# Wide attention: shares turned in the value banks, another order of maxima and turns at projections, first spread in the main block

### What does this kernel compute?

```python
# X: (1024, 128) of one batch; Wq, Wk, Wv: (128, 16 * 64)
q, k, v = X @ Wq, X @ Wk, X @ Wv              # split into 16 heads of 64
p = softmax(q @ k.T * 64 ** -0.5)             # (1024, 1024) for each head
out = concat(p @ v) @ Wpost
```

### What does the change do?

It does four things. (1) The shares are no longer a fill: they are transposed behind the last step of their group's value products into the unused quarter of banks 4 to 7, and ScalarE copies them in `keep_raw`. (2) Keys and values of the next pair are projected after units 8 and 12 of a pair instead of 7 and 13, and a projection that is the next fill is issued ahead of the value products of the same iteration. (3) Around a projection VectorE turns the unit before it at once and takes two maxima in a row behind that. (4) The spread of the first pair's values is issued at the start of the main block.

```diff
-    SHARED_AT = 2
-    MADE_AT = {4: 0, 7: 1, 13: 2}
+    MADE_AT = {4: 0, 8: 1, 12: 2}
...
-        if u % GROUP == SHARED_AT and u >= GROUP:
-            fills.append(("shares", u // GROUP - 1))
-    fills.append(("shares", GROUPS - 1))
...
@@ block ahead of the main one, SyncE
-                    for done in ("vc", "k"):
-                        sp.wait_ge(S[done], 1)
+                    sp.wait_ge(S["k"], 1)
                     given.load_pair(sp, slice(2, 3), 0, S["third"])
-                    spread_values(sp, bufs[0], S["spread_0"])
@@ main block, SyncE
+                    spread_values(sp, bufs[0], S["spread_0"])
                     for e in range(1, PAIRS):
@@ weigh
                         if step == STEPS - 1:
-                            ins.then_inc(S["pv"], 1)
+                            shares(m)

                     def shares(m):
-                        first = banks(("shares", m)).start
-                        wait_drained(place["shares", m])
                         pe.wait_ge(S["wide"], m + 1)
                         for t in range(GT):
-                            ins = pe.transpose(k.bank[:, first, P * t:P * t + P], wide[:, 2 * t:2 * t + 2, :].rearrange("p a b -> p (a b)"), k.ident[:, :])
-                        ins.then_inc(S["shared"], 1)
+                            ins = pe.transpose(k.bank[:, 4 + t, P:2 * P], wide[:, 2 * t:2 * t + 2, :].rearrange("p a b -> p (a b)"), k.ident[:, :])
+                        ins.then_inc(S["pv"], 1)
@@ TensorE's loop over the units
                         while at <= place["unit", min(u + AHEAD, U) - 1]:
                             fill(at)
                             at += 1
+                        if at < len(fills) and fills[at][0] == "make":
+                            fill(at)
+                            at += 1
                         m, step = divmod(u - GROUP - LAG, GROUP)
                         if m >= 0 and step % 2 == 0:
                             weigh(m, step // 2)
-                    fill(at)
@@ VectorE's loop
+                    ahead = [u for u in range(U) if fills[place["unit", u] - 1][0] == "make"]
                     for u in range(U):
                         greatest(u)
-                        if u:
+                        if u and u not in ahead:
                             turn(u - 1)
+                        if u + 1 in ahead:
+                            turn(u)
@@ ScalarE
                     def keep_share(m):
-                        act.wait_ge(S["shared"], m + 1)
                         if m:
                             act.wait_ge(S["o"], m)
-                        act.copy(share[:, :, :].rearrange("p a b -> p (a b)"), k.bank[:, banks(("shares", m)).start, :]).then_inc(S["share"], 1)
+                        act.copy(share[:, :, :], k.bank[:, 4:8, P:2 * P]).then_inc(S["share"], 1)

                     def keep_raw(m):
                         act.wait_ge(S["pv"], m + 1)
+                        keep_share(m)
                         act.copy(outputs(m), k.bank[:, 4:8, 0:P].rearrange("p r (t q) -> p r t q", q=32)).then_inc(S["raw"], 1)
```

More of the change, by code:

```diff
@@ L1517, in wide_attention @@
             "q", "k", "v", "qc", "kc", "vc", "swapped_0", "swapped_1", "spread_0", "spread_1", "third", "loaded_0", "loaded_1", "gelu", "mm", "s",
-            "made", "kept", "scores", "top", "exp", "turned", "pv", "recip", "wide", "shared", "share", "raw", "o")}
+            "made", "kept", "scores", "top", "exp", "turned", "pv", "recip", "wide", "share", "raw", "o")}
         with ExitStack() as actx:
@@ L1636, in wait_drained @@
                         kind, n = fills[i - 2]
-                        pe.wait_ge(S[{"unit": "exp", "make": "kept", "shares": "share"}[kind]], n + 1)
+                        pe.wait_ge(S[{"unit": "exp", "make": "kept"}[kind]], n + 1)
                     def scores(u):
@@ L1665, in fill @@
                         kind, n = fills[i]
-                        {"unit": scores, "make": make, "shares": shares}[kind](n)
+                        {"unit": scores, "make": make}[kind](n)
                     def weigh(m, step):
@@ L1773, in _ @@
                             continue
[L1774 to L1778, removed]
                         exponent(n)
@@ L1783, in _ @@
                             keep_raw(n // GROUP - 2)
-                    keep_raw(GROUPS - 1)
+                    for m in (GROUPS - 2, GROUPS - 1):
+                        keep_raw(m)
                 @block.gpsimd
@@ L1797, in spread @@
                         if m:
-                            pool.wait_ge(S["shared"], m)
+                            pool.wait_ge(S["pv"], m)
                         pool.tensor_copy(wide[:, :, :], total[:, m % 2, :].unsqueeze(2).to_broadcast([P, GROUP, DH])).then_inc(S["wide"], 1)
```

### What did one profiled run look like?

The page is one execution under the profiler, slowest core; times in us unless marked ns, Lnnn a source line. Parts: engine busy times, 40 slices in busy tenths (PEclk is TensorE's granted clock), DMA queues, the critical chain, the costliest instruction groups (busy, mean ns, idle before and its releaser), DMA issues. The chain is left out here.

```text
span 1687.3 us, 42235 instructions; the slowest of 8 cores (1664.2 to 1687.3 us)
## 1 busy us (share of the span) xinstructions
PE 1358.5 (81%) x18146; PEld 808.6 (48%) x18146; DVE 1078.4 (64%) x1505; ACT 705.8 (42%) x1231; POOL 243.2 (14%) x216
## 2 busy tenths in 40 slices
PE   7999899664888888886578777879789788788785
PEld 3445389541555555455232642642463464365354
DVE  4824466435888887892847637637657666665663
ACT  4433355313555455542424324325345344354343
POOL 0001203300000100001004204203102201211210
PEclk9989999858999999999879899889899899899888
DMA  8001046113332321223004103103102201301300
GB/s 238 1 1 56 30 127 174 47 39 77 70 70 58 70 58 39 54 54 108 21 6 98 40 24 87 40 13 84 54 14 60 72 2 43 94 2 36 95 2 17
DMA packets 78987, 95.90 MB, mean 57 GB/s; under 512 B 11008, under 2 KB 65040, under 8 KB 77392
## 3 DMA queue, kind: packets, MB, share of 16 engines
q1 hardware_dynamic: 76432, 84.91, 19.0%
q0 software_dynamic: 2368, 8.29, 1.7%
HBM read 48.34 MB, written 5.24 MB: 32 GB/s over the span
## 5 line engine op out<-in xcount | busy, mean ns | idle before, releaser
L1712 DVE TENSOR_REDUCE l2a_top<-banks 128x1 f32<-128x1024 f32 x128 | 153.8, 1202 | 64.4 <-PE banks L1649 57.7
L1649 PE MATMUL banks<-l2a_k,l2a_q 64*128 64x512 f32 x512 | 139.6, 643 | 54.4 <-ACT s_branch L1748 26.9
L1681 PEld LDWEIGHTS banks<-l2a_pt,l2a_v 32*64 32x64 f32 x8192 | 121.0, 131 | 60.5 <-issue 60.5
L1681 PE MATMUL banks<-l2a_pt,l2a_v 32*64 32x128 f32 x8192 | 138.5, 276 | 11.4 <-issue 11.4
L1748 ACT ACTIVATE g_branch<-banks,l2a_top 128x1024 f32<-128x1024 f32 x64 | 71.3, 1115 | 98.5 <-DVE l2a_top L1712 98.5
L1748 ACT ACTIVATE s_branch<-banks,l2a_top 128x1024 f32<-128x1024 f32 x64 | 71.3, 1114 | 76.1 <-DVE l2a_top L1712 76.1
L1649 PEld LDWEIGHTS banks<-l2a_k,l2a_q 64*128 64x128 f32 x512 | 42.4, 188 | 112.8 <-ACT s_branch L1748 49.7
L2644 PE MATMUL banks<-l3f_sh,l3f_wq 128*128 128x448 f32 (+6 forms) x192 | 84.4, 522 | 13.6 <-PEq L2795 6.4
L2633 PE MATMUL banks<-l3f_sq,l3f_heads 128*16 128x448 f32 (+6 forms) x192 | 79.0, 495 | 9.3 <-ACT l3f_sq L2614 9.3
L1935 PE MATMUL banks<-l3a_k,l3a_q 128*128 128x512 f32 x128 | 73.2, 702 | 14.7 <-PEq L2594 14.7
L2691 POOL TENSOR_TENSOR l3f_k<-l3f_k,l3f_part 128x480 f32<-128x480 f32 (+5 forms) x48 | 50.2, 1047 | 237.5 <-DVE l3f_part L2716 237.5
(11 more groups left out here) (430 smaller groups left out, 2819.4 us busy)
## 6 DMA issues: line engine op xcount, KB each, us to landing
l2a_v<-l2a_ot SPq DMA_DIRECT2D x128, 128.0 KB, 3.2
l3f_wq<-in_l3f_wqk SPq DMA_DIRECT2D x7, 1024.0 KB, 4.9
moe_ew<-in_moe_experts SPq DMA_DIRECT2D x16, 386.0 KB, 5.1
l2a_q<-l2a_q SPq DMA_DIRECT2D x16, 256.0 KB, 3.7
l3f_wv<-in_l3f_wv SPq DMA_DIRECT2D x7, 512.0 KB, 5.6
l3f_wo<-in_l3f_wo SPq DMA_DIRECT2D x7, 512.0 KB, 3.7
l3f_rot<-l3f_straight SPq DMA_DIRECT2D x32, 112.0 KB, 2.3
l3f_rot<-l3f_straight SPq DMA_DIRECT2D x32, 104.0 KB, 2.2
```

The costliest lines, as they stand in the source:

```text
L1649: ins = pe.matmul(k.bank[:, first + c, :], b.q[r, h ^ c, P * qi:P * qi + P], b.k[r, h, :], start=True, stop=True)
L1681: ins = pe.matmul(k.bank[DH * h:DH * h + DH, 4 + r, 0:P], b.v[rows, n, DH * h:DH * h + DH], pt[rows, m % 2, h, n, :, :].rearrange("p a b - ...
L1712: dve.tensor_reduce(top[:, u % 4:u % 4 + 1], both(banks(("unit", u))), AX.X, ALU.max, negate=True).then_inc(S["top"], 1)
```

### How fast was the old version?

| | before |
|---|---|
| time, median of 3 runs | 1694.5 us (1688.3 to 1780.68) |
| the profiled execution | 1689.06 us |
| its span, slowest core | 1687.3 us (cores: 1664.2 to 1687.3) |
| PE busy | 1358.5 us (81%) |
| DVE busy | 1078.4 us (64%) |
| ACT busy | 705.8 us (42%) |
| POOL busy | 243.2 us (14%) |
| DVE maxima, L1712, x128 | 153.8 us busy, 64.4 us idle ahead of them |
| PE scores, L1649, x512 | 139.6 us busy, 54.4 us idle ahead of them |

### What was predicted before the run?

The prediction took VectorE's loop in the main block, a maximum (1.2 us) and a turn (1.23 us) for each of 128 units, as the bound. Its terms, -9 -8.5 -3 +19, made about -1.5 us: likeliest 1687 us, range 1672 to 1698.

### Did it help?

The kernel now needs 0.54% more time.

| | before | after |
|---|---|---|
| time, median of 17 runs each | 1693.11 us (lowest 1686.66) | 1701.63 us (lowest 1696.17) |
| ratio, 95% interval | | 1.0054 (1.0035 to 1.0073) |
| the profiled execution and its span | 1689.06, 1687.3 us | 1702.94, 1701.2 us |
| first projection to first scores, median of 8 cores | 20.2 us | 10.3 us |
| the stage: first scores of the main block to the next block's first transpose, median of 8 cores | 392.3 us | 412.9 us |

The kernel became slower by 0.54%, some 9 us. The last two rows come from the timelines of the eight cores of each profiled execution and place it: the stage starts 9.9 us earlier and then takes 20.6 us longer, +11 in all.

The account below looks back on a forecast made before the run.

Parts of the forecast that it names:

- start: Start of the main block: moving the first pair's spread, 11.3 us on SyncE, lets first scores start 8 to 9 us earlier.
- shares: Score-bank ring in the main block: 15 inner share fills leave it, each having cost 0.2 or 1.32 us; about 9 us gained.
- first pair: First pair of heads: no value products stand behind two of its projections, so 3 us come back.
- projections: 21 projections ahead of value products: 0.9 us for queries, 1.4 keys, 0.75 values; 3 us a pair, 18 to 19 in all.
- the chain: From a maximum's end to the next-but-one: exponential 1.28, projection 2.0, value products 2.0, scores 1.2, together 6.5 us.
- The other end that was named: Main block: the new order covers the projections after all, 1655 us; faster by over 2% was given 0.04.
- The slow end: Main block: keys' and values' delays also push following value products, some 2 us more per projection, 1730 us; slower was given 0.02.

### Why was the prediction wrong?

The prediction was 1687 us, within 1672 to 1698, as the sum of four terms: start -8.5, shares -9, first pair -3, projections +19. The kernel before took 1693.11 us and the change 1701.63 us, a ratio of 1.0054. With a sum of -1.5 us the 1687 start from some 1688.5, near the profiled execution's 1689.06; the median before is 1693.11, so some 4.6 of the 14.6 us between forecast and result lie in the starting point. The steps that failed are the gain of the shares and TensorE's clock, which no term held.

The main cause: a projection issued ahead of a quarter of the value products makes TensorE wait for the exponential whose banks the projection needs, while value products that need nothing stand behind it, and then both stand ahead of the scores that VectorE waits for. With that one edit undone and everything else of the change kept, the stage of the wide attention took 369.2 us instead of 412.9 (392.3 before). These 43.7 us, 2.3 for each of the 19 projections that have value products behind them, outweigh the 33 us that the rest of the change gives. They hold two effects of the same idling: the longer chain ahead of the scores, and a lower clock of TensorE behind it.

- The start, said to gain 8 to 9 us because SyncE's 11.3 us of issuing held the block's end: right. It gained 9.9 us (20.2 to 10.3 from the first projection to the first scores), and the spread moved alone gained 9.7.
- The shares, said to give back 9 us once they left the ring of score banks: this step failed. With spread and shares moved and nothing else, the stage was 0.9 us shorter than with the spread alone. I had counted the waits that go, not the new ones: in a pair of heads 1.26 us of waiting went and 1.18 came elsewhere. About half of the new is that the 0.66 us of shares now stand behind the last value products and ahead of the scores, where a maximum then waited 1.21 us instead of 0.62.
- The projections, said to let VectorE wait 1.9 us instead of 1.32 while its early turns (the unit before the projection at once, then two maxima in a row) cover a part: the chain was right. The 1.9 holds a slip of addition: a turn, a maximum and two turns at 1.23 and 1.2 us are 4.9 us and not 4.6, which leaves 1.6 of the chain's 6.5; at full clock the wait was 1.70 us. The new orders together, places, early issue and early turns, cost 22.7 us (390.2 to 412.9) where 19 less 3 for the first pair were said. Where the clock was full they cost less than said: from a pair's first maximum to the next pair's, the second, sixth and seventh pairs took 48.3, 49.8 and 49.5 us with the change and 47.1, 48.6 and 47.2 with spread and shares alone, on average 1.6 us a pair where 3 were said. The net hid large terms of both signs: +44 for the early issue, -12 for the early turns, -9 for the places.
- TensorE's clock, which no term held: this step failed, too. I wrote down the idle time ahead of the projection only as a delay; behind such idling, 2.44 us in one place, the granted clock fell to 0.50 for some 3 us. One and the same pair, with the same 2.31 us of idling ahead of its first projection, took 48.3 us on the three cores with a granted clock of 1.00, 49.9 on three with 0.97 and 51.6 on two with 0.93, so 1.6 us for each slow stretch. Over 300 us of the stage the granted clock was 0.94 to 0.97 where it had been 0.99. An estimate from that, 0.035 of some 247 us busy, is 9 us. Six pairs at the orders' 1.6 us and these 9 us make some 19 of the 22.7; the rest was not taken apart. With matmuls added to fill the idle time the clock stayed at 0.99 and the stage took 410.6 us, but the work added was longer than the idle time, so that run does not give the clock's share. The early issue costs without the clock as well: between two projections of values at full clock, with the same quantising steps, a pair took 47.6 us with the change (413.80 to 461.40 on core 7) and 43.35 with the early issue undone (410.42 to 453.77), and six such differences would be 25.5 us.
- The sum: -9.9 at the start, -1 for the shares and +22.7 for the orders make about +12; the timelines show +11, the whole time +9. Of the first pair's 3 us, 1.2 came back: from its first scores to the second pair's first maximum it took 45.6 us with spread and shares alone and 44.4 with the change.
- The other end that was named, the new order covering the projections after all and 1655 us, is what half of it does: with early turns and the projections behind the value products, start and stage together took 379.6 us against 412.5 before, 33 us less. The slow end, 2 us more for each projection and 1730 us, did not come: 22.7 us are 1.1 for each of the 21.

The largest new wait of the profile pointed the wrong way. The turns waited 18.3 us for the shares, where they had not waited at all; but with the turns put back as before the change, the maxima waited 92.5 us instead of 50.5 and the stage took 12.8 us longer. With the projections behind the value products, where the clock was near full either way (0.97 to 1.00), putting them back cost 12.0 us.

### What carries over to other kernels?

On an engine that works in order, what can run at once belongs ahead of what has to wait: here swapping a projection that waited for its banks with value products that did not was worth 44 us of a 413 us stage, counting the clock that the idling had let fall. Before work is moved out of one queue, follow what stands behind it at its new place; the shares left one ring and delayed the scores from the other side. A wait that appears at one instruction is a loss only if the next one could have started earlier; put the old order back and see whether the wait moves on.

### What did the runs show of the hardware?

The granted clock of TensorE fell to 0.50, 1.2 of 2.4 GHz, at 537.2 us behind 2.44 us of idling, and not at 551.16 us behind 2.55 us, where it stayed at 1.00. Behind the first of the two a projection of queries took 3.54 us instead of 1.98. One and the same pair of heads took 1.6 us longer for each such stretch: 48.3 us at a granted clock of 1.00, 49.9 at 0.97 and 51.6 at 0.93. Matmuls of zero weights in the idle time kept the clock at 0.99. The row that lies wholly in such a stretch shows 0.50, that of a pair without one 1.00. The Trainium skill, "TensorE: Matmul & The Clock Gate", section "What's actually happening", gives 1.2 and 2.4 GHz as the two levels of this gate, and the trace agrees.
